# Graph attention with residual and layer norm: spread head weights turned by transposes, q and k first by slices of the contraction, folds by half bursts

**Trace summary.** The page is one execution under the profiler, slowest core; times in us unless marked ns, Lnnn a source line. Parts: engine busy times, 40 slices in busy tenths (PEclk is TensorE's granted clock), DMA queues, the critical chain, the costliest instruction groups (busy, mean ns, idle before and its releaser), DMA issues.

```text
span 101.9 us, 2736 instructions; the slowest of 8 cores (99.5 to 101.9 us)
## 1 busy us (share of the span) xinstructions
PE 89.7 (88%) x956; PEld 77.6 (76%) x956; DVE 69.2 (68%) x284; ACT 66.1 (65%) x244; POOL 57.5 (56%) x65
## 2 busy tenths in 40 slices
PE   5997999999999999999999999999992497999600
PEld 5982778888997888887889899989991496889500
DVE  0125565905987089898965499969999709959850
ACT  5406627998799978893868996999997064310000
POOL 2000003798259929999289965940598864333870
PEclk9999999999999999999999999999999759999997
DMA  2979999999610000000000000000000222020224
GB/s 53 208 251 266 284 286 327 123 165 264 266 42 0 6 0 0 0 6 0 6 0 0 0 10 3 0 0 6 0 3 0 77 81 80 0 84 0 80 77 154
DMA packets 4014, 8.18 MB, mean 80 GB/s; under 512 B 416, under 2 KB 2464, under 8 KB 4000
## 3 DMA queue, kind: packets, MB, share of 16 engines
q1 hardware_dynamic: 4000, 8.00, 28.8%
HBM read 6.42 MB, written 1.57 MB: 78 GB/s over the span
## 4 chain that ended last, share of the span: by engine, by line
PE 61%; DVE 13%; DMA 7%; ACT 6%; issue 5%; POOL 4%; SPq 1%; POOLq 1%; DVEq 0%
PE ps_proj L320 12%; PE ps_proj L322 11%; PE ps_proj L321 11%; PE ps_probsT L392 8%; DMA neg_scores<-x_turned 7%; PE ps_scores L380 6%; PE ps_proj L416 5%; PE ps_o L399 5%; ACT probs L559 3%; DVE nonzero L713 2%; POOL rstd L262 2%; DVE bn L764 2%; DVE neg_scores L702 2%; DVE z L758 2%; DVE weight L726 1%
## 5 line engine op out<-in xcount | busy, mean ns | idle before, releaser
L559 ACT ACTIVATE probs<-neg_scores,neg_max 128x128 f32<-128x128 f32 x96 | 37.1, 392 | 0.6 <-DVE neg_max L702 0.6
L702 DVE CUSTOM_DVE_ANT_0 neg_scores<-ps_scores,adj_sb 128x128 f32<-128x128 f32 x96 | 21.1, 286 | 4.7 <-PE ps_scores L380 4.7
L559 ACT ACTIVATION_READ_ACCUMULATOR probs<-neg_scores,neg_max 128x1 f32 x96 | 18.4, 192 | 0.0
L237 POOL TENSOR_TENSOR folded<-neg_scores 128x1024 f32<-128x1024 f32 x6 | 14.4, 2396 | 6.1 <-DVE neg_max L702 6.1
L320 PE MATMUL ps_proj<-w_hi,xT_hi 128*128 128x384 f32 x48 | 17.3, 361 | 0.0
L568 ACT ACTIVATE probsT<-ps_probsT 128x512 f32<-128x512 f32 x24 | 14.1, 588 | 4.8 <-PE ps_probsT L392 4.8
L322 PE MATMUL ps_proj<-w_lo,xT_hi 128*128 128x384 f32 x48 | 16.2, 337 | 0.0
L321 PE MATMUL ps_proj<-w_hi,xT_lo 128*128 128x384 f32 x48 | 16.1, 335 | 0.0
L392 PE MATMUL ps_probsT<-ident,probs 128*128 128x128 f32 x96 | 14.7, 275 | 0.2 <-ACT probsT L568 0.2
L320 PE MATMUL ps_proj<-xT_hi,w_hi 128*128 128x512 f32 x33 | 13.7, 416 | 0.0
L392 PEld LDWEIGHTS ps_probsT<-ident,probs 128*128 128x128 f32 x96 | 11.3, 140 | 2.8 <-issue 0.6
(11 more groups left out here) (63 smaller groups left out, 163.9 us busy)
## 6 DMA issues: line engine op xcount, KB each, us to landing
xb<-x_rows SPq DMA_DIRECT2D x2, 768.0 KB, 18.3
out<-z SPq DMA_DIRECT2D x8, 192.0 KB, 1.9
neg_scores<-x_turned SPq DMA_DIRECT2D x3, 256.0 KB, 5.8
neg_scores<-w_qk SPq DMA_DIRECT2D x4, 192.0 KB, 6.8
x_raw<-x_turned SPq DMA_DIRECT2D x1, 768.0 KB, 11.4
probsT<-w_v SPq DMA_DIRECT2D x1, 576.0 KB, 9.2
z<-w_o SPq DMA_DIRECT2D x1, 576.0 KB, 14.1
adj_sb<-adj SPq DMA_DIRECT2D x2, 256.0 KB, 10.8
```

Of the source, the lines that this page charges most:

```text
L237: pool.tensor_tensor(half, neg_scores[b % 2][:, :, 0:N // 2], neg_scores[b % 2][:, :, N // 2:N], ALU.add).then_inc(halved, 1)
L559: ex = act.activation(probs[:, s % PROBS, j, :], neg_scores[n][:, h, :], ACT.Exp, bias=neg_max[n][:, h:h + 1], scale=-1.0, accum_out=prob_ ...
L702: op = dve.tensor_tensor_reduce(neg_scores[n][:, h, :], ps_scores[j][:, i * N:(i + 1) * N], adj_sb[:, G, :], -2.0, NEG_INIT, ALU.add, ALU.min,
```

**Old kernel.**

| what | value |
|---|---|
| median of 3 runs | 103.84 us (103.81 to 112.03) |
| the profiled execution: its own time | 103.75 us |
| its span, slowest core (core 6) | 101.9 us; the cores lie between 99.5 and 101.9 us |
| busy: PE, DVE, ACT, POOL | 89.7, 69.2, 66.1, 57.5 us |
| chain that ended last | PE 61%, DVE 13%, DMA 7%, ACT 6%, issue 5%, POOL 4% |
| granted clock of TensorE, by slices of 2.5 us | 9 tenths or more, but for 7 and 5 in slices 32 and 33 |

**Reference program.**

```python
q = (x @ Wq.T).reshape(b, n, 12, 32)
k = (x @ Wk.T).reshape(b, n, 12, 32)
v = (x @ Wv.T + bv).reshape(b, n, 12, 32)
scores = einsum('bqhd,bkhd->bhqk', q, k) * 384 ** -0.5 + (adj + adj)[:, None]
row_nonzero = any(scores != 0, axis=-1, keepdims=True)
scores = where(row_nonzero, scores, -inf)
p = nan_to_num(softmax(scores, axis=-1))
out = einsum('bhqk,bkhd->bqhd', p, v).reshape(b, n, 384)
y = x + out @ Wo.T + bo
result = (y - mean(y)) / sqrt(var(y) + 1e-5)          # over the features
```

**Patch.**

1. The weight of a head is written over 32 columns by VectorE (one operation of 128x512 a burst instead of 128x16), and PE turns a cell's 128 columns by one transpose, instead of four matmuls of 32 rows.
2. Wq and Wk come as three slices of the contraction for the first 256 output columns and one load for the last 128. PE makes the first q and k for two column groups together, slice by slice, in four PSUM banks. More of the projections then lie ahead of the first scores.
3. GpSimd folds the scores by half bursts; the quarters have two buffers.
4. Near the end, `low_heads(4)` goes ahead of `normalise(2)` on GpSimd, and on VectorE `statistics(0)` ahead of `find_zero_rows(4)`, and `head_weights(4)` ahead of `residual(2)` and `find_zero_rows(5)`. The warm-up has 10 and 4 rounds instead of 9 and 7.

```diff
-FIRST_WARM, SECOND_WARM = 9, 7
+FIRST_WARM, SECOND_WARM = 10, 4
...
-        weight = sb("weight", [P, SLOTS])
+        weight_rows = sb("weight_rows", [P, BURST * P])
...
-            load_x0(0)
-            load_w(0, 0)
-            load_x0(1)
-            load_x0(2)
-            load_w(0, 1)
-            load_w(1, 0)
-            load_w(1, 1)
-            load_w(2, 0)
+            for c in range(CK):
+                load_x0(c)
+                load_first(c)
+            sp.dma_start(w_third_raw, w_third).then_inc(w_third_loaded, DMA)
             load_adj(0)
-            load_w(2, 1)
...
             def fold_scores(b):
-                pool.wait_ge(biased, BURST * (b + 1))
-                if b:
-                    pool.wait_ge(quartered, b)
-                pool.tensor_tensor(half, neg_scores[b % 2][:, :, 0:N // 2], neg_scores[b % 2][:, :, N // 2:N],
-                                   ALU.add).then_inc(halved, 1)
-                pool.wait_ge(halved, b + 1)
-                if b:
-                    pool.wait_ge(sum_done, b)
-                pool.tensor_tensor(quarter, half[:, :, 0:N // 4], half[:, :, N // 4:N // 2], ALU.add)\
-                    .then_inc(quartered, 1)
+                for part in range(2):
+                    heads = slice(part * HALF * RG, (part + 1) * HALF * RG)
+                    folds = 2 * b + part + 1
+                    pool.wait_ge(biased, HALF * folds)
+                    if b:
+                        pool.wait_ge(quartered, folds - 2)
+                    pool.tensor_tensor(half[:, heads], neg_scores[b % 2][:, heads, 0:N // 2],
+                                       neg_scores[b % 2][:, heads, N // 2:N], ALU.add).then_inc(halved, 1)
+                    pool.wait_ge(halved, folds)
+                    if b >= 2:
+                        pool.wait_ge(sum_done, b - 1)
+                    pool.tensor_tensor(quarter[b % 2][:, heads], half[:, heads, 0:N // 4], half[:, heads, N // 4:N // 2],
+                                       ALU.add).then_inc(quartered, 1)
...
             normalise(1)
+            low_heads(4)
             normalise(2)
-            low_heads(4)
...
+                for c in range(CK - 1):
+                    pe.wait_ge(x_high, c + 1)
+                    pe.wait_ge(w_high, c + 1)
+                    for stage in outs:
+                        part(stage, c, w_hi, xT_hi, c == 0, False)
+                    pe.wait_ge(x_split, c + 1)
+                    for stage in outs:
+                        part(stage, c, w_hi, xT_lo, False, False)
+                    pe.wait_ge(w_split, c + 1)
+                    for stage in outs:
+                        part(stage, c, w_lo, xT_hi, False, False)
                     if c == 0:
                         warm_up(SECOND_WARM)
-                mm.then_inc(q_ready, 1)
+                pe.wait_ge(x_high, CK)
+                pe.wait_ge(w_high, CK)
+                for stage in outs:
+                    part(stage, CK - 1, w_hi, xT_hi, False, False)
+                    pe.wait_ge(x_split, CK)
+                    part(stage, CK - 1, w_hi, xT_lo, False, False)
+                    pe.wait_ge(w_split, CK)
+                    part(stage, CK - 1, w_lo, xT_hi, False, True).then_inc(q_ready if stage[0] == "q" else k_ready, 1)
...
             def turn_cell_weights(bank, i):
-                for j in range(RG):
-                    head = weight[:, i * RG + j:i * RG + j + 1].to_broadcast([P, D])
-                    mm = pe.matmul(bank[j * D:(j + 1) * D, i * N:(i + 1) * N], head, ident[:, :], start=True, stop=True,
-                                   tile_position=(0, j * D))
-                return mm
+                return pe.transpose(bank[:, i * N:(i + 1) * N], weight_rows[:, i * P:(i + 1) * P], ident[:, :])
...
             project_first()
-            project_k(0, 0)
-            project_q(0, 1)
             scores(0)
-            project_k(0, 1)
             project_q(0, 2)
+            project_k(0, 2)
             turn_probs(0)
-            project_k(0, 2)
-            turn_probs(1)
             scores(1)
             project_v(0)
+            turn_probs(1)
+            project_v(1)
             turn_probs(2)
-            project_v(1)
+            project_v(2)
             turn_probs(3)
-            project_v(2)
+            project_v(3)
             turn_probs(4)
-            project_v(3)
             turn_probs(5)
             turn_weights(0)
...
-                dve.tensor_tensor(weight[:, heads], nonzero[n][:, heads], recip[:, heads], ALU.mult)\
-                    .then_inc(weight_done, 1)
+                def spread(x):
+                    wide = x[:, heads].rearrange("p (h a) -> p h a", a=1)
+                    return wide.to_broadcast([P, heads.stop - heads.start, D])
+                dve.tensor_tensor(weight_rows[:, :].rearrange("p (h d) -> p h d", d=D)[:, heads, :],
+                                  spread(nonzero[n]), spread(recip), ALU.mult).then_inc(weight_done, 1)
...
             keep_k(0, 0)
-            w_low_part(2, 0)
-            w_low_part(2, 1)
+            keep_k(0, 1)
             add_bias(0)
             add_bias(1)
             add_bias(2)
-            keep_k(0, 1)
             add_bias(3)
...
+            statistics(0)
             find_zero_rows(4)
-            statistics(0)
             weigh_heads(3)
             residual(1)
             statistics(1)
+            head_weights(4)
+            residual(2)
+            statistics(2)
             find_zero_rows(5)
-            residual(2)
-            head_weights(4)
-            statistics(2)
             weigh_heads(4)
```

More of the change, by code:

```diff
@@ L20, with graph_attention_layernorm @@
 BURST = 4
-FIRST_WARM, SECOND_WARM = 9, 7
+FIRST_WARM, SECOND_WARM = 10, 4
 PROBS, PROBS_T = 3, 8
 Z = 4
-def graph_attention_layernorm(nc, x_turned, x_rows, adj, w_qk, w_v, w_o, bv, bo, out):
+def graph_attention_layernorm(nc, x_turned, x_rows, adj, w_first, w_third, w_v, w_o, bv, bo, out):
     GRAPHS, N, C = out.shape
@@ L45, in graph_attention_layernorm @@
     cells += [(4, 1), (5, 1), (4, 2), (5, 2), (6, 1), (6, 2), (7, 1), (7, 2)]
-    stages = [("q", 0, 0), ("k", 0, 0), ("q", 0, 1), ("k", 0, 1), ("q", 0, 2), ("k", 0, 2),
+    stages = [("q", 0, 1), ("k", 0, 1), ("q", 0, 2), ("k", 0, 2),
               ("v", 0), ("v", 1), ("v", 2), ("v", 3), ("turn", 0), ("q", 1, 0), ("k", 1, 0), ("q", 1, 1), ("k", 1, 1),
@@ L86, in graph_attention_layernorm @@
         neg_max = [sb(f"neg_max{n}", [P, SLOTS]) for n in range(2)]
-        folded = sb("folded", [P, (N // 2 + N // 4) * SLOTS])
+        folded = sb("folded", [P, (N // 2 + 2 * (N // 4)) * SLOTS])
         score_sum = sb("score_sum", [P, SLOTS])
@@ L107, in graph_attention_layernorm @@
         half = folded[:, 0:SLOTS * N // 2].rearrange("p (h k) -> p h k", h=SLOTS)
-        quarter = folded[:, SLOTS * N // 2:].rearrange("p (h k) -> p h k", h=SLOTS)
+        quarter = [folded[:, SLOTS * (2 + n) * N // 4:SLOTS * (3 + n) * N // 4].rearrange("p (h k) -> p h k", h=SLOTS)
+                   for n in range(2)]
         x0_raw = flat(neg_scores[0])[:, 0:CK * TOK].rearrange("p (c n) -> p c n", c=CK)
[L110 to L113, removed]
+        w_first_raw = flat(neg_scores[1])[:, 0:CK * 4 * P].rearrange("p (c n m) -> p c n m", c=CK, n=2)
+        w_third_raw = folded[:, 0:2 * CK * P].rearrange("p (n c m) -> p n c m", n=2, c=CK)
         wo_raw = z_sb[:, 0:CK, :]
@@ L122, in graph_attention_layernorm @@
         x0_loaded = [sem(f"x0_loaded{c}") for c in range(CK)]
-        wqk_loaded = [sem(f"w{kind}_loaded{t}") for t in range(CK) for kind in "qk"]
+        w_first_loaded = [sem(f"w_first_loaded{c}") for c in range(CK)]
+        w_third_loaded = sem("w_third_loaded")
         wv_loaded, wo_loaded = sem("wv_loaded"), sem("wo_loaded")
@@ L162, in bank_of, with first_columns, third_columns @@
         def bank_of(stage):
+            if stage in (("q", 0, 0), ("k", 0, 0)):
+                return ps_o if stage[0] == "q" else ps_probsT
             return ps_proj[stages.index(stage) % 2]
-        def w_columns(w, n, t):
-            return w[:, n, :, t * P:(t + 1) * P]
+        def first_columns(w, c):
+            return w[:, 0:2, c, 0:2 * P]
+        def third_columns(w):
+            return w[:, 0:2, :, 2 * P:C]
         def tokens(G):
@@ L182, in _, with load_first @@
         def _(sp):
-            def load_w(t, n):
-                sp.dma_start(wqk_raw[t][:, n], w_qk[t][:, n]).then_inc(wqk_loaded[2 * t + n], DMA)
+            def load_first(c):
+                sp.dma_start(w_first_raw[:, c], w_first[c]).then_inc(w_first_loaded[c], DMA)
             def load_x0(c):
@@ L313, in warm_up @@
                 for _ in range(times):
-                    pe.matmul(ps_o[:, 0:N], zeros[:, :], zeros[:, :], start=True, stop=True)
+                    pe.matmul(ps_scores[0][:, 0:N], zeros[:, :], zeros[:, :], start=True, stop=True)
             def three_pass(dst, lhs_hi, lhs_lo, rhs_hi, rhs_lo, before=None):
```

(62 more changed lines are left out.)

**Outcome.** Change in run time: -4.0%.

The changed kernel is faster: 0.960 of the time of the kernel before, with a 95% interval from 0.952 to 0.968. The executions that this ratio uses took 99.5 us after and 103.2 to 103.8 us before.

The account below looks back on a forecast made before the run. Mostly PE-bound, with ScalarE's exponentials from 17 us until burst 0's turn and VectorE's order from 70 to 80 us; -0.3 + 1.7 + 1.5 + 1.2 + 0.2 = 4.3 us, less 0.1 for waits, gave 99.6 us (97.5 to 102.1).

Parts of the forecast that it names:

- the main mechanism near the end: Between 70 and 80 us VectorE's order bounds the kernel; shorter folds and earlier burst 4 weights cut PE's 3.47 us idle.
- the start: Before the first scores: 36 instead of 27 matmuls, scores at about 15.4 against 15.11 us; a loss of 0.3 us.
- the turned weights: Bursts 0, 1 and 2 on PE's path: four transposes (0.44 us) replace 32 matmuls (1.01 us), gaining 1.7 us.
- the end: From burst 4's check on: gains of 1.5 us, 1.2 us and 0.2 us.
- nearer weights: Burst 4: shorter folds, and weights ahead of the residual and the other check, bring them 1.5 us nearer, wide write paid.
- the clock: Burst 4's turn took 1.93 us at lowered clock; four transposes and perhaps a kept clock gain 1.2 us.
- the last half bursts: At the kernel's last half bursts: a gain of 0.2 us.
- The small operation held up by GpSimd: Burst 4's sum check on VectorE was held up for 1.87 us while GpSimd folded the scores.
- the way to a slower kernel: PE idles between 24 and 32 us, its clock falls, and wide writes wait behind GpSimd: 104.8 us; slower by over 2%: 0.03.

**Why the prediction was right, and which of its steps were wrong.**

The time was right (99.6 us forecast, 99.5 us measured), and the main mechanism near the end was right, but that the number came out so closely is luck: two terms were wrong by about 2 us each, in opposite directions. The forecast has the changed kernel 1.4 us ahead (-0.3 for the start, 1.7 for the turned weights) when the end begins, and it was 0.6 us behind there; it has 2.9 us for the end, and the end gave 4.7 us.

**The main cause.** The time fell by 4.1 us because the end became 4.7 us shorter (27.1 us instead of 31.8 us from the first output projection on). Of these, 3.2 us are the way to the softmax weights of burst 4, for which PE stood idle 3.47 us before and 0.53 us after, and 1.5 us are PE's clock, which before fell behind that wait on seven of eight cores (from the turn to the end 21.4 us on a core with the dip, 19.9 us on the one without) and now stays up. With the old order near the end put back alone the weights came 2.0 us later and the kernel took 101.6 to 102.3 us instead of 99.5 us; with whole folds put back alone they came 1.0 us later and it took 99.8 us. The order is thus the largest single part.

**The end, forecast at 2.9 us (1.5 for nearer weights, 1.2 for the clock, 0.2 for the last half bursts): right in mechanism, too small.** The mis-sized term is the 1.5 us for nearer weights, which was 3.2 us. Two delays went, and I had counted hardly more than one: VectorE's check of burst 4 for rows that are all zero shrank from 1.87 to 0.18 us (1.7 us), and the same check of burst 5 and one residual, 1.9 us of VectorE's time, moved behind the weights; the wide write gave 0.4 to 0.5 us back. The clock's term was nearly right (1.5 us for the dip).

**The small operation held up by GpSimd: shown.** With whole folds put back, the check of 16 elements took 1.20 us and ended together with a fold of 2.39 us that had started before it; with half folds it took 0.18 us. In the kernel before it took 1.87 us and ended with such a fold too (at 74.8 us). The Trainium skill, on the page SBUF — State Buffer, in the section "SBUF: two separate sides", says that a VectorE instruction with two SBUF inputs and a GpSimd instruction that reads SBUF cannot run together and that the one that comes later is blocked until the other instruction has ended. By that rule the price is the rest of GpSimd's instruction, and the traces agree: 1.17 us of the fold were left when the check of 1.20 us began. They agree the other way round too: where the wide write came first (77.11 us), GpSimd's operation of the same shape took 1.76 us instead of 1.27 us. The same hold-up is still in the changed kernel: the write of the weights of the last burst's first half takes 1.50 us beside the operation in which GpSimd makes the low parts of burst 4 (0.43 us when nothing holds it), and PE waits 1.04 us for it. With whole folds that write happened to begin before GpSimd's operation, took 0.68 us, and PE waited 0.2 us; that is why the half folds, worth 1.0 us where they act, are worth only 0.35 us in all.

**The turned weights, forecast at 1.7 us for three bursts: 1.25 us.** With the 32 matmuls put back alone the kernel took 100.74 us (one execution) instead of 99.5 us. The forecast subtracted two durations of the chain, 1.01 and 0.44 us, which are counted from the end of one group to the end of the next. The groups overlap, and the chain books the products with v right behind at 1.01 us instead of 0.87 us, so that the burst gains 0.43 us and not 0.57 us. From start to start the products take as long as before (1.01 and 0.99 us), and the whole, turns, products and all, is 0.44 us shorter: 1.3 us for three bursts.

**The start, forecast at a loss of 0.3 us: it loses 2.3 us.** With the start put back alone the kernel took 97.2 us instead of 99.5 us. That the projections done early would bring nothing, because ScalarE sets the pace until the last turn of burst 0, was right. The step that failed is that nothing more would come of it. PE had 1.91 us with nothing to do before that turn, and behind it the granted clock fell from 2.4 to 1.2 GHz on five of six cores, for 1.6 us. The other 0.7 us are the first scores, and with them that turn, coming later. Filling the hole with matmuls of zeros kept the clock up behind it on all eight cores. I had named this fall only as the way to a slower kernel, and had left it out of the likeliest case. The second miss: the first scores did start where I had put them (15.4 us forecast, 15.4 us on core 0), but the 15.11 us that I compared with was the latest of eight cores; in the median over the cores they start 0.8 us later than with the old start, not 0.3 us.

**The way to a slower kernel.** Half of it came true (the idle stretch and the fall of the clock), and it was paid for by the end. The other half did not: the seven wide writes of a core (five of 128x512, two of 128x256) took 1.12 us in the median, where a full one that nothing holds up takes 0.69 us, but near the end only one of the long ones lay in PE's way.

**The parts don't add up.** Put back one at a time, the parts cost 2.4, 0.35, 1.25 and -2.3 us, 1.7 us together, while the change brought 4.1 us. The largest piece of the missing 2.4 us is the clock near 80 us, worth 1.5 us: either the order or the half folds alone already keep it up on most cores. With the old order alone, 2.5 us idle lowered it on two of eight cores; with whole folds alone, 1.5 us idle on none. Another 0.7 us are a hold-up that both shorten: the check of burst 4 took 1.87 us before, and with the new order and whole folds only 1.20 us. That these are the shared pieces is my reading of the traces; no run took order and folds back together.

**What to carry to other kernels.**

Look for the in-order queue that releases the bottleneck engine at the end, and put what that engine waits for ahead of all that is only due later: here moving one small group of VectorE's work was worth more than shortening PE's own. Doing work early on an engine that something else paces only moves its idle time together into one hole, and on PE a hole of 1.9 us cost another 1.6 us in clock on most cores. Before GpSimd gets a long instruction, ask which VectorE operation with two SBUF inputs will come up against it and who waits for that one. And when a forecast starts from one core's times, look where that core lies among the eight.

**What the runs showed of the hardware that I had not expected.**

Behind an idle stretch of 1.9 us on PE the granted clock fell to its lower level on 18 of 28 cores; from the last projection before it to the next products PE did nothing but transposes for 3.8 us (on six of the 28 cores, which turned the weights by 32 matmuls, for 3.3 us and more). Near the end it fell behind 2.5 us idle (3.6 us with nothing but transposes) on only two of eight cores, behind 3.5 us (3.9 us) on seven of eight, and behind 1.5 us (2.5 us) on none of eight. So the length of the idle stretch alone does not put these cases in order; what the transposes do to the clock no run isolates. Cores that ran the same program with the same idle time differ: on one core the fall was absent, and it ended 2.3 us before another, 0.6 us of which it had been ahead already. And a VectorE operation that GpSimd holds up is not shown as waiting but as busy: the check of 16 elements stands in the timeline with 1.87, 1.20 or 0.18 us, whichever the operation beside it leaves.
